# Four engine orders and a bank choice laid out again in a software-pipelined transformer kernel

## What was changed

The steps, their arithmetic and their semaphores are untouched. Each engine's list has the same steps in another order; a few steps move to the next round (`n_clip:4`, `n_clip:5`, `b_mask:1`), others far within their own (`a_context_stats` is now near the head of the list of VectorE, for instance), and PE_BANKS gives the dense steps, in their new order, other banks. The list of TensorE and the banks are shown whole, the others by their first and last lines.

```diff
@@ -65,68 +65,67 @@
 
 
 PE_ORDER = steps_of("""
-    a_scores:0 c_down:0 a_scores:1 c_down:1 c_down:2 a_scores:2 c_down:3 a_context_turn a_scores:3
-    a_probs_turn:0 a_scores:4 d_turn5:0 c_down:4 a_scores:5 c_down:5 a_probs_turn:1 c_down:6 a_scores:6
-    a_attend:0 a_probs_turn:2 d_turn5:1 a_attend:1 a_scores:7 a_probs_turn:3 a_attend:2 a_project:6 a_scores:8
-    a_attend:3 c_down:7 a_probs_turn:4 a_scores:9 a_probs_turn:5 b_context a_oturn:0 a_attend:4 a_scores:10
-    b_turn:0 a_probs_turn:6 a_scores:11 a_attend:5 d_drive a_probs_turn:7 b_turn:1 a_scores:12 a_attend:6
-    c_turn:0 a_attend:7 c_turn:1 a_probs_turn:8 a_oproj:0 a_scores:13 a_oturn:1 a_attend:8 a_probs_turn:9
-    b_gate:0 a_scores:14 a_probs_turn:10 a_oproj:1 b_up:0 c_query3:0 a_probs_turn:11 a_attend:9 a_scores:15
-    a_attend:10 c_query3:1 a_probs_turn:12 b_gate:1 y_scores:0 a_attend:11 a_probs_turn:13 a_project:7
-    y_scores:1 a_probs_turn:14 a_attend:12 a_attend:13 y_scores:2 b_gate:2 a_probs_turn:15 b_up:1 a_oturn:2
-    y_probs_turn:0 a_attend:14 a_attend:15 a_oproj:2 y_probs_turn:1 a_oturn:3 y_scores:3 y_attend:0
-    y_probs_turn:2 a_oproj:3 y_attend:1 y_probs_turn:3 b_gate:3 y_attend:2 y_oturn:0 y_probs_turn:4 y_attend:3
-    b_up:2 a_turn:0 y_attend:4 a_turn:1 y_probs_turn:5 y_oproj:0 a_project:8 a_project:9 b_gate:4 y_oturn:1
-    y_probs_turn:6 x_scores:0 y_attend:5 x_scores:1 y_probs_turn:7 b_up:3 y_oproj:1 x_scores:2 b_gate:5 b_gate:6
-    x_scores:3 y_attend:6 y_oturn:2 b_gate:7 y_oproj:2 y_attend:7 x_scores:4 b_up:4 x_scores:5 x_probs_turn:0
-    b_key3 n_turn:0 x_probs_turn:1 x_attend:0 n_turn:1 y_oturn:3 x_probs_turn:2 x_attend:1 n_project:0
-    n_project:1 x_oturn:0 x_probs_turn:3 x_scores:6 x_attend:2 b_up:5 y_oproj:3 x_attend:3 x_scores:7
-    x_probs_turn:4 n_project:2 x_oproj:0 x_probs_turn:5 n_project:3 n_project:4 b_up:6 n_project:5 b_up:7
-    x_oturn:1 x_attend:4 x_probs_turn:6 x_attend:5 x_oproj:1 x_oturn:2 x_probs_turn:7 x_oproj:2 x_attend:6
-    x_attend:7 x_oturn:3 b_value3 x_oproj:3
+    a_scores:0 a_scores:1 c_down:0 c_down:1 c_down:2 a_scores:2 c_down:3 a_scores:3 d_turn5:0 a_probs_turn:0
+    a_scores:4 c_down:4 a_probs_turn:1 a_scores:5 c_down:5 c_down:6 a_scores:6 a_context_turn a_attend:0
+    c_down:7 a_probs_turn:2 a_scores:7 d_turn5:1 a_project:6 a_probs_turn:3 a_attend:1 a_attend:2 a_scores:8
+    a_attend:3 a_probs_turn:4 a_scores:9 d_drive a_oturn:0 a_probs_turn:5 a_scores:10 a_oproj:0 c_turn:0
+    a_probs_turn:6 a_attend:4 a_scores:11 a_probs_turn:7 a_attend:5 b_turn:0 c_turn:1 a_attend:6 a_scores:12
+    a_attend:7 b_turn:1 a_probs_turn:8 c_query3:0 a_scores:13 a_probs_turn:9 b_gate:0 a_attend:8 a_oturn:1
+    a_probs_turn:10 a_scores:14 a_attend:9 a_oproj:1 a_probs_turn:11 c_query3:1 b_up:0 a_scores:15 a_attend:10
+    a_probs_turn:12 a_attend:11 a_project:7 b_context y_scores:0 a_probs_turn:13 b_gate:1 a_attend:12
+    a_attend:13 a_oturn:2 a_probs_turn:14 y_scores:1 a_oproj:2 y_scores:2 a_attend:14 a_probs_turn:15 b_gate:2
+    y_probs_turn:0 a_attend:15 b_gate:3 a_oturn:3 y_probs_turn:1 y_attend:0 a_oproj:3 b_up:1 y_probs_turn:2
+    y_attend:1 b_up:2 y_probs_turn:3 y_oturn:0 y_attend:2 y_probs_turn:4 a_turn:0 a_turn:1 y_scores:3 y_attend:3
+    a_project:8 y_probs_turn:5 a_project:9 y_oproj:0 y_attend:4 y_oturn:1 y_attend:5 y_probs_turn:6 x_scores:0
+    b_gate:4 y_probs_turn:7 x_scores:1 x_scores:2 b_up:3 b_gate:5 x_scores:3 b_gate:6 y_attend:6 y_oproj:1
+    y_oturn:2 y_attend:7 x_probs_turn:0 b_up:4 y_oproj:2 x_probs_turn:1 n_turn:0 b_gate:7 b_up:5 x_scores:4
+    x_scores:5 x_attend:0 x_attend:1 y_oturn:3 x_probs_turn:2 x_oturn:0 n_turn:1 x_scores:6 b_key3 n_project:0
+    x_probs_turn:3 x_oproj:0 b_up:6 n_project:1 x_attend:2 x_attend:3 x_probs_turn:4 x_scores:7 y_oproj:3
+    x_oturn:1 x_probs_turn:5 n_project:2 b_up:7 n_project:3 x_oproj:1 x_attend:4 x_attend:5 x_probs_turn:6
+    n_project:4 x_oturn:2 x_attend:6 x_probs_turn:7 x_oproj:2 x_attend:7 n_project:5 x_oturn:3 x_oproj:3
+    b_value3
 """)
 
 
 PE_BANKS = """
-    1010110110 1010101010 1001001001 1010101010 1010100101 0100110101 010100010
+    1010101000 0101011011 0011010010 1100101101 0101010110 1010100110 100110110
 """
 
 ACT_ORDER = steps_of("""
-    a_exp:0 a_exp:1 a_exp:2 a_context_turn_out a_exp:3 d_turn5_out:0 a_exp:4 a_exp:5 d_turn5_out:1 a_exp:6
-    a_exp:7 a_out:0 a_round:6 a_exp:8 a_out_T:0 b_context_out a_exp:9 b_turn_out:0 a_exp:10 b_turn_out:1
...
-    n_round:2 n_round:3 x_exp:6 x_out:1 n_round:4 x_exp:7 n_round:5 x_out_T:1 x_out:2 x_out_T:2 x_out:3
-    x_out_T:3
+    a_exp:0 a_exp:1 a_exp:2 a_exp:3 d_turn5_out:0 a_exp:4 a_exp:5 a_context_turn_out a_exp:6 d_turn5_out:1
+    a_exp:7 a_out:0 a_round:6 a_exp:8 a_out_T:0 d_drive_out a_exp:9 c_turn_out:0 a_exp:10 b_turn_out:0
...
+    b_gate_out:7 x_out:0 y_out_T:3 x_out_T:0 n_turn_out:1 x_exp:4 b_key3_out n_round:0 x_exp:5 n_round:1 x_out:1
+    x_out_T:1 x_exp:6 x_exp:7 n_round:2 x_out:2 n_round:3 x_out_T:2 n_round:4 x_out:3 x_out_T:3 n_round:5
 """)

 DVE_ORDER = steps_of("""
-    b_stats:0 b_value3_out' d_mean a_max:0 x_res:3' b_stats:1 a_max:1 d_norm:0 a_factor:0 a_max:2 c_add:0
-    d_norm:1 a_max:3 a_factor:1 a_factor:2 a_probs_T:0 b_mean a_max:4 a_factor:3 c_stats:0 a_max:5 a_probs_T:1
...
-    x_max:6 n_clip:2 x_res:0 x_max:7 n_clip:3 x_factor:6 b_gated:6 x_factor:7 x_probs_T:5 b_gated:7
-    a_context_norm x_probs_T:6 n_clip:4 y_stats:2 x_probs_T:7 x_res:1 x_res:2 n_clip:5 y_stats:3
+    d_mean n_clip:4' b_stats:0 d_norm:0 x_res:3' n_clip:5' a_max:0 d_norm:1 b_stats:1 a_max:1 a_context_stats
+    a_factor:0 a_max:2 b_value3_out' a_factor:1 a_max:3 a_probs_T:0 c_add:0 a_factor:2 a_max:4 b_mean c_stats:0
...
+    x_probs_T:4 x_max:7 y_res:3 n_clip:1 x_factor:6 x_probs_T:5 b_gated:7 x_factor:7 x_res:1 y_stats:1 y_stats:2
+    x_probs_T:6 y_stats:3 n_clip:2 x_probs_T:7 a_context_norm x_res:2 n_clip:3
 """)

 POOL_ORDER = steps_of("""
-    d_rstd a_probs:0 a_probs:1 b_rstd a_probs:2 a_probs:3 a_probs:4 n_bias:2' b_bias:3' n_bias:3' b_bias:0
-    a_probs:5 a_probs:6 a_probs:7 c_rstd b_mask:2' b_bias:1 a_probs:8 c_bias:0 c_bias:1 b_mask:3' a_probs:9
...
+    n_bias:2' b_bias:3' n_bias:3' d_rstd a_probs:0 a_probs:1 a_probs:2 a_probs:3 a_probs:4 b_rstd a_probs:5
+    c_rstd a_probs:6 a_probs:7 a_probs:8 a_probs:9 b_mask:1' b_bias:0 a_probs:10 b_mask:2' b_bias:1 a_probs:11
...
 """)
```

More of the change, by code:

```diff
@@ L97 @@
[L97 to L101, removed]
@@ L102 @@
-    b_key3_out n_turn_out:0 n_turn_out:1 y_out_T:3 x_exp:4 x_exp:5 x_out:0 n_round:0 x_out_T:0 n_round:1
-    n_round:2 n_round:3 x_exp:6 x_out:1 n_round:4 x_exp:7 n_round:5 x_out_T:1 x_out:2 x_out_T:2 x_out:3
-    x_out_T:3
+    a_exp:0 a_exp:1 a_exp:2 a_exp:3 d_turn5_out:0 a_exp:4 a_exp:5 a_context_turn_out a_exp:6 d_turn5_out:1
+    a_exp:7 a_out:0 a_round:6 a_exp:8 a_out_T:0 d_drive_out a_exp:9 c_turn_out:0 a_exp:10 b_turn_out:0
+    c_turn_out:1 a_exp:11 a_out:1 b_turn_out:1 c_query3_out:0 a_exp:12 a_out_T:1 b_gate_out:0 a_exp:13 a_exp:14
@@ new lines @@
+    c_query3_out:1 a_round:7 a_out:2 b_context_out a_exp:15 a_out_T:2 y_exp:0 b_gate_out:1 b_gate_out:2
+    y_probs_T:0 a_out:3 b_gate_out:3 a_out_T:3 y_probs_T:1 y_exp:1 y_probs_T:2 y_exp:2 y_probs_T:3 y_out_T:0
+    y_probs_T:4 a_turn_out:0 a_turn_out:1 a_round:8 y_exp:3 a_round:9 y_probs_T:5 y_out_T:1 y_probs_T:6
+    b_gate_out:4 x_exp:0 x_exp:1 b_gate_out:5 y_probs_T:7 b_gate_out:6 y_out_T:2 x_exp:2 x_exp:3 n_turn_out:0
+    b_gate_out:7 x_out:0 y_out_T:3 x_out_T:0 n_turn_out:1 x_exp:4 b_key3_out n_round:0 x_exp:5 n_round:1 x_out:1
@@ L105 @@
+    x_out_T:1 x_exp:6 x_exp:7 n_round:2 x_out:2 n_round:3 x_out_T:2 n_round:4 x_out:3 x_out_T:3 n_round:5
 """)
 DVE_ORDER = steps_of("""
-    b_stats:0 b_value3_out' d_mean a_max:0 x_res:3' b_stats:1 a_max:1 d_norm:0 a_factor:0 a_max:2 c_add:0
-    d_norm:1 a_max:3 a_factor:1 a_factor:2 a_probs_T:0 b_mean a_max:4 a_factor:3 c_stats:0 a_max:5 a_probs_T:1
-    b_norm:0 a_factor:4 a_max:6 n_stats:0 a_factor:5 a_probs_T:2 a_max:7 a_probs_T:3 a_max:8 a_factor:6 b_norm:1
-    a_factor:7 a_probs_T:4 c_add:1 a_max:9 c_stats:1 a_factor:8 c_mean a_probs_T:5 a_max:10 a_probs_T:6 a_max:11
@@ L112 @@
[L112 to L116, removed]
@@ L117 @@
-    a_clip:8 a_clip:9 n_norm:1 x_max:0 y_out:2 x_max:1 b_gated:3 x_max:2 y_res:1 x_factor:0 x_factor:1
-    x_factor:2 x_max:3 x_max:4 b_gated:4 x_probs_T:0 y_out:3 y_res:2 x_factor:3 x_probs_T:1 x_max:5 y_stats:0
-    x_factor:4 x_probs_T:2 n_clip:0 x_factor:5 x_probs_T:3 n_clip:1 y_res:3 y_stats:1 b_gated:5 x_probs_T:4
-    x_max:6 n_clip:2 x_res:0 x_max:7 n_clip:3 x_factor:6 b_gated:6 x_factor:7 x_probs_T:5 b_gated:7
-    a_context_norm x_probs_T:6 n_clip:4 y_stats:2 x_probs_T:7 x_res:1 x_res:2 n_clip:5 y_stats:3
+    d_mean n_clip:4' b_stats:0 d_norm:0 x_res:3' n_clip:5' a_max:0 d_norm:1 b_stats:1 a_max:1 a_context_stats
@@ new lines @@
+    a_factor:0 a_max:2 b_value3_out' a_factor:1 a_max:3 a_probs_T:0 c_add:0 a_factor:2 a_max:4 b_mean c_stats:0
```

(22 more changed lines are left out.)

## What the kernel has to compute

```python
# block 0
h1 = _ln(x, ln1_g, ln1_b)
x = _attn(h1, h1, a1_wq, ..., d_q1, d_k1, d_v1, d_w1) + x          # quantised q, k, probabilities, v
h2 = _ln(x, ln2_g, ln2_b)
x = _attn(h2, context, a2_wq, ..., d_q2, d_k2, d_v2, d_w2) + x
h3 = _ln(x, ln3_g, ln3_b)
a, g = jnp.split(h3 @ ff_w1 + ff_b1, 2, axis=-1)
x = a * jax.nn.gelu(g, approximate=False) @ ff_w2 + ff_b2 + x
# block 1
x = x + _mha(_layernorm(x, g1, beta1), _layernorm(ctx, g1, beta1), W_qkv, b_qkv, W_o, b_o)
U = (_layernorm(x, g2, beta2) @ W_in.T + b_in) @ Bmat
s = silu(s @ A.T) + u_t                                             # scan over the 256 tokens
out = x + states @ Cmat + (program_probs.mean(axis=1) @ W_prog.T + b_prog)
```

## The kernel as it stood

| what | value |
|---|---|
| time, median of 3 | 2676.66 us (2674.26 to 2679.39) |
| the profiled execution | 2671.8 us, span 2670.0 us, granted clock 0.939 of full speed |
| PE busy | 2367.7 us, 89% |
| DVE busy | 1940.7 us, 73% |
| ACT busy | 1497.6 us, 56% |
| POOL busy | 1149.3 us, 43% |
| chain that ended last | PE 71%, DVE 15%, issue 7%, ACT 4% |

### Profiler output for the unedited kernel

How to read it: one execution, slowest core, us unless ns; L and a number is a source line. 1 busy time by engine, 2 the same in 40 slices (tenths; PEclk the granted TensorE clock), 3 DMA queues, 4 the chain that set the end, 5 groups by cost and what they waited for, 6 DMA issues and landing times.

```text
span 2670.0 us, 50023 instructions
## 1 busy us (share of the span) xinstructions
PE 2367.7 (89%) x15050; PEld 1563.8 (59%) x15067; DVE 1940.7 (73%) x4516; ACT 1497.6 (56%) x3645; POOL 1149.3 (43%) x1767
## 2 busy tenths in 40 slices
PE   4668899999999898989899999989898989887997
PEld 3444666566666565656566566666565666554554
DVE  3787879887888888888878887888888887522012
ACT  2556665756574757566575757574757575323320
POOL 1555545454463636454545455363635454210000
PEclk9678999999999899999899998999999999998996
DMA  5000000000000000000000000000000000000024
GB/s 160 1 3 1 4 1 19 1 19 1 17 4 4 17 3 18 1 20 1 20 1 20 1 20 1 4 17 4 17 1 20 1 12 1 8 8 17 8 89 148
DMA packets 45640, 47.96 MB, mean 18 GB/s; under 512 B 5067, under 2 KB 44971, under 8 KB 45099
## 3 DMA queue, kind: packets, MB, share of 16 engines
q1 hardware_dynamic: 45355, 44.47, 5.4%
HBM read 27.68 MB, written 16.78 MB: 17 GB/s over the span
## 4 chain that ended last, share of the span: by engine, by line
PE 71%; DVE 15%; issue 7%; ACT 4%; POOL 1%; SPq 1%; DMA 1%; DVEq 1%; ACTq 0%; POOLq 0%
PE bankG L1309 14%; PE bankG L1097 10%; PE bankG L1332 8%; PE bankG L1116 6%; DVE nmA L890 4%; PE bankG L1104 4%; PE bankO L1385 4%; PE bankG L1092 3%; PE bankT L1192 3%; PE bankT L1433 3%; PE bankS L1449 2%; PE bankS L1353 2%; ACT p_s L635 2%; PE bankT L1277 2%; PE bankT L1092 2%
## 5 line engine op out<-in xcount | busy, mean ns | idle before, releaser
L635 ACT ACTIVATE p_s<-bankS,biA,scale 128x256 f32<-128x256 f32 x1024 | 563.4, 563 | 179.1 <-DVE biA L893 164.8
L529 POOL TENSOR_SCALAR pq_s<-p_s,rA 128x256 f16<-128x256 f32 x1024 | 496.0, 484 | 381.6 <-DVE rA L899 279.8
L1309 PE MATMUL bankG<-hB,w_s 128*128 128x512 f32 x1024 | 493.7, 605 | 13.0 <-DVE gates L994 5.4
L890 DVE TENSOR_REDUCE nmA<-bankS 128x4 f32<-128x1024 f32 x256 | 311.1, 1215 | 49.6 <-PE bankS L1179 49.1
L545 POOL TENSOR_TENSOR pm<-p_s,r 128x616 f32<-128x616 f32 x128 | 157.2, 1228 | 414.0 <-DVE r L965 408.4
L1309 PEld LDWEIGHTS bankG<-hB,w_s 128*128 128x128 f32 x1024 | 181.2, 190 | 173.4 <-issue 131.4
L1332 PE MATMUL bankG<-w_s,gates 128*128 128x256 f32 x1024 | 261.5, 404 | 0.8 <-DVE v L987 0.8
L1192 PE MATMUL bankT<-ident,pq_s 128*128 128x128 f16 x2048 | 173.6, 233 | 78.8 <-DVE pt_s L908 73.7
L618 ACT ACTIVATE rawA<-bankG,round_s,inv_step 128x512 f32<-128x512 f32 (+2 forms) x160 | 121.4, 759 | 206.4 <-PE bankG L1097 138.4
L1192 PEld LDWEIGHTS bankT<-ident,pq_s 128*128 128x128 f16 x2048 | 137.3, 104 | 151.2 <-DVE pt_s L908 67.4
L1332 PEld LDWEIGHTS bankG<-w_s,gates 128*128 128x128 f32 x1024 | 195.9, 200 | 39.7 <-issue 13.5
(11 more groups left out here) (159 smaller groups left out, 4663.5 us busy)
## 6 DMA issues: line engine op xcount, KB each, us to landing
xr<-in_x SPq DMA_DIRECT2D x16, 512.0 KB, 3.9
out<-xr SPq DMA_DIRECT2D x16, 512.0 KB, 2.9
xr<-out SPq DMA_DIRECT2D x32, 256.0 KB, 2.7
out<-xr SPq DMA_DIRECT2D x32, 256.0 KB, 2.2
wsq_s<-in_wsq SPq DMA_DIRECT2D x4, 768.0 KB, 9.8
cx<-in_ctx SPq DMA_DIRECT2D x16, 154.0 KB
w_s<-in_w SPq DMA_DIRECT2D x1, 2048.0 KB, 13.3
w_s<-in_w SPq DMA_DIRECT2D x1, 1024.0 KB, 13.4
```

The lines of the kernel that those rows point to most:

```text
L529: pool.tensor_scalar(pq1[:, g % 2, h], p1[:, g % 3, h], rA[:, g, h:h + 1], SHIFT, ALU.mult, ALU.add).then_inc(a_q.sem, 1)
L635: act.activation(p1[:, g % 3, h], bankS[:, 2 * (g % 2) + h // 2, h % 2 * T:(h % 2 + 1) * T], ACT.Exp, bias=biA[:, g, h:h + 1], scale=scale ...
L890: dve.tensor_reduce(nmA[:, g], bankS[:, half:half + 2].rearrange("p n (h m) -> p (n h) m", h=2), AX, ALU.max, negate=True).then_inc(a_mx.s ...
L1309: mm = pe.matmul(bankG[:, G.bank[name, f]], w1_s[:, s, at:at + P], hB[:, s, :], start=(s == 0), stop=(s == NC - 1))
```

## Expected

The prediction took TensorE to bound the rounds, with only about 12 us idle a round able to shrink; 1.0 us net over about 14 rounds' worth gave 2676.7 - 14 = 2662.7, given as 2662 us, range 2632 to 2692 us.

## On the chip

The kernel needs nearly the same time, 0.34% less.

| | before | after |
|---|---|---|
| time, median of 18 each | 2674.47 us | 2665.51 us |
| ratio, with its 95% interval | | 0.9966 (0.9957 to 0.9975) |
| the profiled execution | 2671.8 us, span 2670.0 us | 2663.65 us, span 2661.9 us |
| granted clock over the span | 0.939 | 0.943 |
| PE busy, DVE busy | 2367.7 us, 1940.7 us | 2364.2 us, 1910.4 us |

A forecast was written before the change was run, and what follows sets the result against it.

The forecast's parts named there:

- its sum: Whole kernel: 1.0 us a round net over about 14 rounds' worth of full work, 2676.7 - 14 = 2662.7 us.
- its 12 us of idle time a round: TensorE in a round of 143.9 us: works about 131.5 us, idle about 12 us, the only part that can shrink.
- The turns wait 4.5 us a round for evictions: TensorE's turns of probabilities wait for VectorE's eviction of the one turn bank: 57.1 us over 12.6 rounds.
- The example: Old TensorE list: turns 4 and 5 have one score step between, 0.54 us; new list has at least two everywhere.
- the later deferral of the two clips: Two clips deferred; with the wider spacing of turns, claimed to give back 1.0 us a round net.
- Other waits open, 1.0 us a round remains, 14 us in all: TensorE's rounds: net gain after other waits open, 1.0 us a round over about 14 rounds' worth, 14 us.
- The issue time stays: TensorE's score matmuls waiting for nothing but issue: 17.6 us over 12.6 rounds, 1.4 us a round, unchanged.
- The other side: VectorE's added steps before the round's first maximum make TensorE wait 1.5 us more: 2698 us; slower by over 0.2%: 0.30.

## Review

### Why the prediction was right, and what its sum left out

Forecast were 2662 us and 0.5% less time; measured were 2665.51 us against 2674.47, 0.34% less. A copy of the new kernel with sixteen empty instructions, which moved nothing, measured 0.9987 of the old one on its chip (0.9970 to 1.0005), so the gain may be smaller than that.

**The main cause.** The new lists are faster because TensorE waits less for VectorE to evict turned probabilities: that wait fell from 57.1 to 11.7 us over 1810 us of rounds. Both halves of it work by themselves. In the old kernel, moving two groups of statistics behind the evictions on VectorE alone gave 2657.26 us against 2667.14 (ratio 0.9966); moving two products ahead of the turns on TensorE alone gave 2650.37 us against 2670.96 (0.9924). Putting two statistics steps back ahead of the evictions in the new kernel raised the time to 1.0046 of the old, though the wait itself grew by only 0.4 us a round there and TensorE's slower matmuls made up the rest.

What these waits gave back is not idle time. From round 2 to the end of the loop TensorE stood idle for 141.4 us before and 143.6 us after, since other waits opened, and was busy 18.3 us less with the same matmuls. By the traces' record of the granted clock, 133 us of these rounds were at half clock (1.2 GHz) before and 92 us after (102 us in a second trace of the same lists). As an estimate from these two, 41 us less at half clock is some 20 us of work, which covers the 18.3 us. In the kernel before, such stretches begin about the end of each of the two 1.9 us waits for evictions in a round, here ahead of and behind the second (1325.6 to 1327.5 us; columns as in the earlier trace rows):

```profile
1322.00:1325.60 3.60, 3.04 (x35) 1.92 (x32) 3.27 (x6) 2.45 (x10) 2.73 (x6) 1.00 0.01 2
1327.50:1330.20 2.70, 2.66 (x19) 1.46 (x20) 2.66 (x4) 1.71 (x6) 2.52 (x5) 0.50 0.03 6
```

The split between idle and slow time differs from run to run: with VectorE's moves alone the gain in the loop was idle time (11.4 of 13.6 us), with TensorE's alone mostly busy time (10.4 of 15.8 us). What the new banks and the lists of ScalarE and GpSimd add was not tried apart.

**Where most of the gain went.** Rounds 2 to 4 became 4.2 us shorter each, the ten rounds behind a jump of the loop only 0.4 us. The trace shows VectorE standing still twice there, 2.59 and 2.10 us, where the old kernel stands still once; the last residual sum of the round before, which frees the bank for the round's first dense matmul, comes late, and TensorE waits 2.4 us a round for it. With sixteen unrelated instructions ahead of VectorE's rounds, which only move its loop's code, the second stop vanished (10 stops in the loop in place of 20, 29.1 us in place of 47.3 us for the 19 of them in that row), and with it one of 11 loads of code a round; the ten rounds fell from 1429.39 to 1397.82 us, and the kernel took 2639.61 us, 0.9893 of the old where the change alone is 0.9966. So 0.73%, about 20 us, twice what the change won, was lost at the second stop, which hangs on where the code lies. The change itself made the stop dear: in its list and banks the round's first dense matmul shares a bank with `x_oproj:3` of the round before, which the late sum empties; in the old ones it shares one with `b_value3`. Moving the late sum to the head of VectorE's list, with the second stop still there, gave 2647.28 us (0.9918).

**Point by point.**

- *TensorE bounds the rounds and only its 12 us of idle time a round can shrink.* The bound is right, the second half is not. In rounds 2 to 4 the idle time of TensorE fell by 4.5 us (29.9 to 25.4) and its busy time by 8.0 us (393.05 to 385.09) with the same matmuls, at a granted clock of 0.98 against 0.96. In the ten loop rounds the idle time even grew by 6.7 us and the busy time fell by 10.3. With the waits went matmuls at half clock behind them, and the sum had no term for that.
- *The turns wait 4.5 us a round for evictions, and wider spacing takes some of it.* Right, and more went than the sum assumed: 3.6 us a round (57.1 less 11.7, over 12.6 rounds). The example was badly chosen: the pair with a single score step between waited 0.5 us; the turns of groups 3 and 6, with three and five steps between them and the turn before, waited 1.9 us each. The number of steps does not tell the wait. What the later deferral of the two clips gave was not tried.
- *Other waits open, 1.0 us a round remains, 14 us in all.* The size came out near (9 us) by luck, by terms that were not in the sum: 8.1 us lost in the fill, 12.5 us won in rounds 2 to 4, 3.7 us won in ten loop rounds. The fill's loss lies in many small waits; its cause was not tried.
- *The issue time stays.* True of TensorE (17.6 and 18.4 us), wrong for VectorE, whose issue stops in the loop grew from 29.5 to 47.3 us. The prediction priced TensorE's alone.
- *The other side: more VectorE steps ahead of the first maximum make TensorE wait 1.5 us a round, 2698 us.* What stands more ahead of the maximum are two clips, a normalisation and the last residual sum; the statistics step was there before. A wait of 2.4 us a round did open at the head of the round, through that sum and not through the maximum, and only behind a jump, where VectorE stops twice; the waits for evictions shrank by more.

### What to carry to other kernels

Compare the rounds that run straight through with those behind a jump of the loop, on every engine and not only on the one that bounds. Here they took 141.0 and 143.3 us in the old kernel and 136.8 and 142.9 us in the new one, and the larger difference pointed to the second stop. An engine's late start after its jump costs whatever another engine needs first from it, so a step that frees a bank for the first matmul of a round belongs at the head of the list, and a loop's code can be tried at another place with a handful of harmless instructions ahead of it; here sixteen small fills moved it and sixteen empty instructions did not. Before judging a new order against an old one, see that both have the same stops there, or the place of the code is measured with it. And add up what the bounding engine is idle and what it is busy apart from each other: a wait that went may come back as another wait, and the gain may lie in the clock.

### What the runs showed of the hardware

**A jump back in a long loop costs microseconds, and may cost twice.** VectorE stood still 2.6 to 3.3 us at each jump, in every kernel of this study, and in the new kernel and three of its variants 1.6 to 2.4 us more a few instructions on. The second stop stayed when longer instructions were put first and went when sixteen instructions ahead of the rounds moved the code; with it went one of the 11 loads of code, 8 KB each, that queue 14 carried in a round. In the new kernel, then in the moved one:

```profile
1280.95 0.32 DVE L762 BATCH_NORM_AGGREGATE mv_l<-st_l 128x2 f32<-128x6 f32 x3 [2.78 <-issue]
1283.37 0.18 DVE L762 BATCH_NORM_AGGREGATE mv_l<-st_l 128x2 f32<-128x6 f32 x1 [2.10 <-issue]
```

```profile
1273.80 0.38 DVE L763 BATCH_NORM_AGGREGATE mv_l<-st_l 128x2 f32<-128x6 f32 x4 [2.90 <-issue]
```

The Trainium skill (Advanced Engine Details and Errata, ISA Cache) says that code is held in lines of 256 instructions, 16 KB, and only two of them. The traces agree in that code comes in pieces of one size and is loaded again in each loop round; but the pieces on this queue were 8 KB, and the measurement decides. That the loop's head lies just ahead of the end of a piece is concluded from the load that went, not read from an address.

**A wait costs more than its length.** In the new kernel TensorE worked at a granted clock of 1.00 (2.4 GHz) up to the end of a round, stood still 1.92 us at its jump and 2.17 us for the late sum, and then had 0.50 (1.2 GHz); the last two rows are the first three steps of `c_down` there and in round 4, where TensorE came to them without the two stops:

```profile
1276.00:1281.90 5.90, 5.16 (x30) 3.77 (x30) 2.45 (x10) 1.53 (x3) 0.19 (x1) 1.00 0.11 34
...
1286.40:1288.60 2.20, 2.12 (x5) 1.76 (x6) 2.13 (x6) 0.00 (x0) 0.00 (x0) 0.50 0.00 0
1288.60:1291.00 2.40, 2.40 (x7) 1.86 (x7) 2.37 (x6) 2.29 (x8) 0.00 (x0) 0.50 0.27 92
```

```profile
1286.48 8.36 PE L1331 MATMUL bankG<-w_s,gates 128*128 128x256 f32 x24 [2.17 <-DVE xr L980]
```

```profile
575.12 5.45 PE L1331 MATMUL bankG<-w_s,gates 128*128 128x256 f32 x24
```

By the Trainium skill (TensorE: Matmul & The Clock Gate, The HAM clock gate) the reduced clock is the default state and activity releases it; the rows agree, full clock in dense work, half behind the two stops. The three steps took 8.36 us in this round and 5.45 us in round 4: 2.9 us lost to the clock beside 2.2 us of waiting.
